# Layer 3 with centring, gamma and constants folded ahead, and a new order of the last stage on four engines

**Profiler page.** The page is one execution under the profiler, slowest core; times in us unless marked ns, Lnnn a source line. Parts: engine busy times, 40 slices in busy tenths (PEclk is TensorE's granted clock), DMA queues, the critical chain, the costliest instruction groups (busy, mean ns, idle before and its releaser), DMA issues. The chain is left out here.

```text
span 298.9 us, 8081 instructions; the slowest of 8 cores (283.2 to 298.9 us)
## 1 busy us (share of the span) xinstructions
PE 275.0 (92%) x2095; PEld 255.9 (86%) x2095; DVE 217.4 (73%) x1055; ACT 210.6 (70%) x798; POOL 92.0 (31%) x211
## 2 busy tenths in 40 slices
PE   5799999999999999999999968998999989969774
PEld 4599998999898999999999957898999988968653
DVE  2489999999898998898999853455555557661852
ACT  1579897998899999999988753654646544527631
POOL 4245434447464644353443210000000003022630
PEclk9689999999999999999999995999999999979968
DMA  5987001211100000000000000000000000000002
GB/s 131 220 220 180 3 1 37 50 27 43 27 4 0 3 4 0 4 0 4 0 3 1 2 1 1 2 0 6 19 2 22 0 14 10 0 3 3 0 18 60
DMA packets 18911, 8.45 MB, mean 28 GB/s; under 512 B 4373, under 2 KB 18856, under 8 KB 18856
## 3 DMA queue, kind: packets, MB, share of 16 engines
q1 hardware_dynamic: 17892, 7.35, 10.2%
q10 hardware_dynamic: 964, 0.46, 0.6%
HBM read 6.37 MB, written 1.05 MB: 25 GB/s over the span
## 5 line engine op out<-in xcount | busy, mean ns | idle before, releaser
L1114 PE MATMUL bank<-xa_s,w_t 128*128 128x128 f32 x384 | 68.9, 287 | 0.7 <-DVE pre_s L855 0.3
L1114 PEld LDWEIGHTS bank<-xa_s,w_t 128*128 128x128 f32 x384 | 57.7, 200 | 2.3 <-DVE pre_s L855 0.8
L491 POOL TENSOR_TENSOR zw_s<-z_s,w_s 128x128 f32<-128x128 f32 x64 | 29.2, 456 | 67.4 <-ACT z_s L588 67.2
L1114 PE MATMUL bank<-w_s,w_t 128*128 128x128 f32 x258 | 43.9, 293 | 0.0
L1114 PEld LDWEIGHTS bank<-w_s,w_t 128*128 128x128 f32 x258 | 33.8, 191 | 1.5 <-DVE w_s L869 0.2
L602 ACT ACTIVATE h_a<-x_res,rs_a 128x128 f32<-128x128 f32 x64 | 30.8, 482 | 5.2 <-DVE rs_a L822 5.2
L700 ACT ACTIVATE r<-bank 128x128 f32<-128x128 f32 x40 | 11.1, 278 | 31.2 <-PE bank L1114 31.2
L849 DVE SCALAR_TENSOR_TENSOR hn_s<-bank,bcol,r_s 128x128 f32<-128x128 f32 x64 | 22.3, 349 | 11.1 <-ACT r_s L579 6.5
L1114 PE MATMUL bank<-m_s,w_t 128*128 128x128 f32 x126 | 27.3, 299 | 0.1
L457 POOL TENSOR_TENSOR rs_a<-rs_a,mhalf 128x2 f32<-128x2 f32 x32 | 25.6, 799 | 2.5
L1157 PE MATMUL bank<-pick,h_a 128*128 128x128 f32 x128 | 25.2, 280 | 0.0
(11 more groups left out here) (193 smaller groups left out, 760.7 us busy)
## 6 DMA issues: line engine op xcount, KB each, us to landing
x_res<-in_x_dram SPq DMA_DIRECT2D x15, 256.0 KB, 6.8
adj_s<-in_adj_dram SPq DMA_DIRECT2D x4, 128.0 KB, 7.2
adjn_scr<-low_s SPq DMA_DIRECT2D x1, 512.0 KB, 4.1
out_dram<-o_s SPq DMA_DIRECT2D x4, 128.0 KB, 2.1
h_own<-h_rows SPq DMA_DIRECT2D x24, 16.0 KB, 1.8
x_res<-in_x_dram SPq DMA_DIRECT2D x2, 128.0 KB, 3.5
w<-in_L_gnn_W_dram SPq DMA_DIRECT2D x2, 128.0 KB, 2.2
w_nat<-in_L_gnn_W_ih_dram ACTq DMA_DIRECT2D x1, 192.0 KB, 4.9
```

What stands on the lines that cost most here:

```text
L491: g_.tensor_tensor(zw_s[:, :], z_s[:, :], w_s[:, t % 2, :], ALU.mult).then_inc(zo_done, 1)
L1114: return mm(out_, l, r, start=start, stop=True, skip_group_check=True)
```

**Timings so far.**

- median of 3 runs: 300.3 us (300.03 to 302.35)
- the profiled execution: 300.87 us, span 298.9 us on core 3
- spans of cores 0 to 7: 289.3, 289.1, 293.6, 298.9, 283.2, 289.9, 295.3, 294.6 us
- granted clock of cores 0 to 7: 0.987, 0.987, 0.983, 0.960, 0.992, 0.964, 0.994, 0.976
- busy, core 3: PE 275.0 us (92%), VectorE 217.4 (73%), ScalarE 210.6 (70%), GpSimd 92.0 (31%)

**Task.**

```python
def _L2_gnn_ref(x, adj, eps, W1, b1, W2, b2):
    aggregated = jnp.einsum('bnm,bmd->bnd', adj, x)
    h = (1.0 + eps) * x + aggregated
    h = jax.nn.relu(h @ W1 + b1)          # 128 -> 256
    return h @ W2 + b2                    # 256 -> 128

def _L3_gnn_ref(x, adj, W_rel, b_rel, W_root, ln_gamma, ln_beta):
    mu = jnp.mean(x, axis=-1, keepdims=True)
    var = jnp.mean(jnp.square(x - mu), axis=-1, keepdims=True)
    h = (x - mu) * jax.lax.rsqrt(var + 1e-5) * ln_gamma + ln_beta
    agg = jnp.einsum('bij,bjh->bih', adj, h)
    conv = jnp.einsum('bkh,ho->bko', agg, W_rel) + b_rel + jnp.einsum('bkh,ho->bko', h, W_root)
    return x + jax.nn.relu(conv)

# the end of reference()
h = jnp.maximum(_layernorm(x, axis=-1), 0.0)
x = x + _L2_gnn_ref(h, adj, ...)
h = jnp.maximum(_layernorm(x, axis=-1), 0.0)
x = x + _L3_gnn_ref(h, adj, ...)
```

**Patch.** The three preparations `fold_weights` (ScalarE, VectorE, PE) and `fold_constants` (GpSimd) work in the rounds: W_rel and W_root get gamma on their rows, and the mean over rows is taken out of them by a product with a matrix of -1/128 (`wrc`); beta and b_rel become one column each, and with the row sums of the adjacency they make a constant for each graph (`const_t`). In the last stage layer 3 then turns relu(x - mean) instead of the normalised tile, multiplies with `wrc`, scales both halves of the product with one factor per node (`scale_y`), and adds the constant by a turn onto the bank of the convolution (`constants`). b2 is added to x by GpSimd instead of by a turn on PE. The additions of eps move from GpSimd to VectorE, x3h moves to GpSimd for pairs 0 and 1, and the orders of all four engines are new. `bConv` is banks 0, 1, 7 and 2. Where the diff has "..." some of the left out lines are the old functions and lists, which stand in the listing above.

```diff
+            def fold_constants(t):
+                if t == FOLD_AT - 52:
+                    g_.memset(avg[:, :], -1.0 / P).then_inc(s_fold0, 1)
+                    g_.memset(brel_col[:, 0:1], 0.0).then_inc(s_fold0, 1)
...
             def r3(i):
                 def step(p):
-                    mv, rs = two(mv3[:, i, :, :], p), two(rs3[:, i, :, :], p)
-                    pool.wait_ge(q_mv[i], 2 * p + 2)
-                    g_.tensor_tensor(rs[:, :, 0:1], mv[:, :, 1:2], epsc[:, 0:2].rearrange("p (a b) -> p a b", b=1),
-                                     ALU.add).then_inc(q_ve[i], 1)
+                    rs = two(rs3[:, i, :, :], p)
                     pool.wait_ge(q_ve[i], p + 1)
                     g_.tensor_tensor(rs[:, :, 1:2], rs[:, :, 0:1], mhalf[:, 0:2].rearrange("p (a b) -> p a b", b=1),
                                      ALU.pow).then_inc(q_rs[i], 1)
                 return step
+            def x2_b2(p):
+                pool.wait_ge(q_h2, 2 * p + 2)
+                g_.tensor_tensor(x_two(p), x_two(p), b2_bc[:, :].rearrange("p (a n) -> p a n", a=1).to_broadcast([P, 2, P]),
+                                 ALU.add).then_inc(q_x2b, 1)
+            def rstd_h3_x(p):
+                pool.wait_ge(q_rs[1], p + 1)
+                pool.wait_ge(q_h3, 2 * p + 2)
+                g_.tensor_tensor(two(rh3_s, p), two(h3_s, p), two(rs3[:, 1, :, 1:2], p).to_broadcast([P, 2, P]),
+                                 ALU.mult).then_inc(q_rh3, 1)
+            def x3h(p):
+                pool.wait_ge(q_rh3, p + 1)
+                g_.tensor_tensor(x_two(p), x_two(p), two(rh3_s, p), ALU.add).then_inc(q_x3h, 1)
+            pool.wait_ge(s_wload3, 16 * NW3)
             rstd2, rstd3, rstd_h3 = r3(0), r3(1), r3(2)
...
+            in_order([(rstd2, 0), (rstd2, 1), (rstd2, 2), (rstd2, 3), (x2_b2, 0), (x2_b2, 1), (x2_b2, 2), (x2_b2, 3),
+                      (rstd3, 0), (rstd_h3_x, 0), (x3h, 0), (rstd3, 1), (rstd_h3_x, 1), (rstd_h3, 0), (rstd3, 2), (x3h, 1),
+                      (rstd_h3, 1), (rstd3, 3), (rstd_h3, 2), (rstd_h3, 3)])
...
+            def fold_weights(t):
+                if t == FOLD_AT:
+                    act.wait_ge(s_wload3, 16 * NW3)
+                    act.wait_ge(s_wt_sb, 10)
+                    a.activation(wrr_g[:, :, :].rearrange("p c n -> p (c n)"), wrr[:, :, :].rearrange("p c n -> p (c n)"), ACT.Copy,
+                                 scale=bcol[:, 14:15]).then_inc(s_gamma, 1)
+                i = t - FOLD_AT - 3
+                if 0 <= i < NP:
+                    act.wait_ge(s_fold, 2)
+                    act.wait_ge(s_rows_ps, i + 1)
+                    a.activation(flat(two(const_t, i)), bPrep[:, 0:2 * P], ACT.Identity,
+                                 scale=beta_cols[:, 0:1], bias=beta_cols[:, 1:2]).then_inc(s_rows, 1)
...
+            def norm2(g):
+                act.wait_ge(q_nm[0], g // 2 + 1)
+                a.activation(h2_s[:, g, :], x_of(g), ACT.Relu, bias=rs3[:, 0, g, 2:3], scale=rs3[:, 0, g, 1:2]).then_inc(q_h2, 1)
+            def centred3(p):
+                act.wait_ge(q_nm[1], p + 1)
+                for g in (2 * p, 2 * p + 1):
+                    a.activation(h3_s[:, g, :], x_of(g), ACT.Relu, bias=rs3[:, 1, g, 2:3]).then_inc(q_h3, 1)
             def copy_agg(p):
                 act.wait_ge(q_agp, 2 * p + 2)
                 a.activation(flat(two(agg_s, p)), banks[0][:, 0:2 * P], ACT.Copy).then_inc(q_ags, 1)
-            def hidden(p):
+            def hidden(half_of):
+                p, c = divmod(half_of, 2)
                 act.wait_ge(q_hip, p + 1)
-                for c in range(2):
-                    a.activation(hid_s[:, p, c, :], (banks[1], banks[7])[p % 2][:, 2 * c * P:2 * (c + 1) * P], ACT.Relu,
-                                 bias=bcol[:, 12 + c:13 + c]).then_inc(q_his, 1)
...
+                a.activation(hid_s[:, p, c, :], (banks[1], banks[7])[p % 2][:, 2 * c * P:2 * (c + 1) * P], ACT.Relu,
+                             bias=bcol[:, 12 + c:13 + c]).then_inc(q_his, 1)
+            def copy_g(p):
+                act.wait_ge(q_h3p, p + 1)
+                a.activation(flat(two(g3_s, p)), banks[3][:, 0:2 * P], ACT.Copy).then_inc(q_g3, 1)
+            def scale_y(p):
                 act.wait_ge(q_y1p, p + 1)
-                a.activation(two(y1_s, p), banks[4 + p % 2][:, :].rearrange("p (j c n) -> p j c n", j=2, c=2)[:, :, 0, :],
-                             ACT.Copy).then_inc(q_y1, 1)
...
+                act.wait_ge(q_rs[2], p + 1)
+                for j in range(2):
+                    a.activation(y_s[:, 2 * p + j, :, :].rearrange("p c n -> p (c n)"), banks[4 + p % 2][:, 2 * j * P:2 * (j + 1) * P], ACT.Copy,
+                                 scale=rs3[:, 2, 2 * p + j, 1:2]).then_inc(q_y1, 1)
+            in_order([(norm2, 0), (norm2, 1), (norm2, 2), (copy_agg, 0), (norm2, 3), (norm2, 4), (copy_agg, 1), (norm2, 5),
+                      (hidden, 0), (hidden, 1), (hidden, 2), (copy_agg, 2), (norm2, 6), (hidden, 3), (norm2, 7),
+                      (hidden, 4), (hidden, 5), (centred3, 0), (copy_agg, 3), (copy_g, 0), (centred3, 1), (hidden, 6),
+                      (hidden, 7), (centred3, 2), (copy_g, 1), (scale_y, 0), (copy_g, 2), (centred3, 3), (scale_y, 1),
+                      (copy_g, 3), (scale_y, 2), (scale_y, 3)])
...
+            def fold_weights(t):
+                if t == FOLD_AT + 2:
+                    dve.wait_ge(s_fold_ps, 1)
+                    v.tensor_tensor(wrc[:, :, :].rearrange("p c n -> p (c n)"), wrr_g[:, :, :].rearrange("p c n -> p (c n)"),
+                                    bPrep[:, 0:2 * P], ALU.add).then_inc(s_fold, 1)
+                    dve.wait_ge(s_fold0, 2)
+                    v.tensor_tensor(beta_cols[:, :], brel_col[:, :], bPrep[:, 2 * P:2 * P + 2], ALU.add).then_inc(s_fold, 1)
...
+            def var_eps(i):
                 def step(p):
-                    mv, rs = two(mv3[:, i, :, :], p), two(rs3[:, i, :, :], p)
-                    dve.wait_ge(q_rs[i], p + 1)
-                    v.scalar_tensor_tensor(out=rs[:, :, 2:3], in0=mv[:, :, 0:1], scalar=-1.0, in1=rs[:, :, 1:2],
-                                           op0=ALU.mult, op1=ALU.mult).then_inc(q_nm[i], 1)
+                    dve.wait_ge(q_mv[i], 2 * p + 2)
+                    v.tensor_scalar(two(rs3[:, i, :, 0:1], p), two(mv3[:, i, :, 1:2], p), LN_EPS, None, ALU.add).then_inc(q_ve[i], 1)
                 return step
+            def mean_rstd2(p):
+                dve.wait_ge(q_rs[0], p + 1)
+                v.scalar_tensor_tensor(out=two(rs3[:, 0, :, 2:3], p), in0=two(mv3[:, 0, :, 0:1], p), scalar=-1.0,
+                                       in1=two(rs3[:, 0, :, 1:2], p), op0=ALU.mult, op1=ALU.mult).then_inc(q_nm[0], 1)
+            def minus_mean3(p):
+                dve.wait_ge(q_mv[1], 2 * p + 2)
+                v.tensor_scalar(two(rs3[:, 1, :, 2:3], p), two(mv3[:, 1, :, 0:1], p), -1.0, None, ALU.mult).then_inc(q_nm[1], 1)
+            def var_eps_h3(p):
+                dve.wait_ge(q_mv[2], 2 * p + 2)
+                dve.wait_ge(q_ve[1], p + 1)
+                v.scalar_tensor_tensor(out=two(rs3[:, 2, :, 0:1], p), in0=two(rs3[:, 1, :, 0:1], p), scalar=LN_EPS,
+                                       in1=two(mv3[:, 2, :, 1:2], p), op0=ALU.mult, op1=ALU.add).then_inc(q_ve[2], 1)
             def x3(p):
                 dve.wait_ge(q_w2p, p + 1)
-                dve.wait_ge(q_h2, 2 * p + 2)
+                dve.wait_ge(q_x2b, p + 1)
                 v.tensor_tensor(x_two(p), x_two(p), half((banks[2], banks[6])[p % 2])[:, 0:2, :], ALU.add).then_inc(q_x3, 1)
             def x3h(p):
-                dve.wait_ge(q_h3, 2 * p + 2)
-                v.tensor_tensor(x_two(p), x_two(p), two(h3_s, p), ALU.add).then_inc(q_x3h, 1)
...
+                dve.wait_ge(q_rs[1], p + 1)
                 for g in (2 * p, 2 * p + 1):
-                    v.tensor_scalar(n3_s[:, g, :], h3_s[:, g, :], mv3[:, 2, g, 0:1], rs3[:, 2, g, 1:2], ALU.subtract,
-                                    ALU.mult).then_inc(q_n3, 1)
+                    dve.wait_ge(q_h3, g + 1)
+                    ins = v.scalar_tensor_tensor(out=x_of(g), in0=h3_s[:, g, :], scalar=rs3[:, 1, g, 1:2], in1=x_of(g),
+                                                 op0=ALU.mult, op1=ALU.add)
+                ins.then_inc(q_x3h, 1)
             def finish_a(p):
                 dve.wait_ge(q_cvp, p + 1)
-                v.tensor_tensor(two(cb_s, p), banks[4 + p % 2][:, :].rearrange("p (j c n) -> p j c n", j=2, c=2)[:, :, 1, :],
-                                brel_bc[:, :].rearrange("p (a n) -> p a n", a=1).to_broadcast([P, 2, P]), ALU.add).then_inc(q_cb, 1)
+                v.tensor_tensor(two(cb_s, p), y_s[:, 2 * p:2 * p + 2, 1, :], half(bConv[p])[:, 0:2, :], ALU.add).then_inc(q_cb, 1)
             def finish_b(p):
                 dve.wait_ge(q_cb, p + 1)
...
             stats2, stats3, stats_h3 = spread3(0, x_of, q_x2, True), spread3(1, x_of, q_x3, True), spread3(2, h3_of, q_h3, False)
```

(124 more changed lines are left out.)

9 lines of the change are left out of this document (removed).

**Outcome.** Change in run time: -1.6%.

The changed kernel takes 295.25 us (294.31 to 296.24), the kernel before in the same comparison 300.16 us (299.15 to 302.35). The ratio is 0.9843, with a 95% interval of 0.9801 to 0.9886: faster by 4.9 us. The forecast time was 295.0 us.

A forecast was written before the change was run, and what follows sets the result against it. The prediction held that no one engine bounds the last stage, where engines hand small tiles to each other. It summed 300.3 - 1.3 - 3 - 2 + 1.2 + 0.8 to 295.0 us, range 291.5 to 299.0.

The forecast's parts named there:

- the place: The change acts in the last stage, on the slowest core between about 264 us and the span's end at 298.9 us.
- The stage is bound by hand-offs between engines, not by one engine: Last stage, 277 to 286 us: no one engine bounds it; PE, VectorE and ScalarE hand small tiles to each other.
- Six fewer filler products move the front up by 1.3 us: Last stage: six of eight keep_busy products go, so its front moves up by about 1.3 us.
- A pair's path shortens by 3 us: Last stage: the turned relu(x - mean) waits for no power and normalising h3 goes; some 3 us gained per pair's path.
- 1.2 us is lost to more ScalarE work and to the orders slipping: Eight wide ScalarE scalings replace four copies, GpSimd gets additions, four orders slip against the hand schedule: 1.2 us lost.
- The clock stays up, 2 us: Last stage: with fewer gaps the clock should stay up, so wide products avoid slow running; 2 us gained.
- The folding costs 0.8 us: Rounds 64 to 70: five added wide ScalarE passes and about 3 us of PE cost 0.8 us.
- The way to the other side: Low clock at the stage's front, staying: some 10 us lost against 6 gained, 304 us; chance of over 1% slower 0.06.

**Why the prediction was right, and which of its terms were not.**

The prediction said 295.0 us and faster; 295.25 us against 300.16 us was measured (ratio 0.9843, interval 0.9801 to 0.9886). The direction and the place hold, and the time lies between the 291.5 and 299.0 us of its range. That it came within 0.3 us is luck: misses in the terms cancel, and the terms as written, 300.3 - 1.3 - 3 - 2 + 1.2 + 0.8, give 296.0 us and not 295.0 us.

**The main cause.** Layer 3's relu no longer waits for GpSimd's power, and the lists of four engines are arranged so that this freedom is used. Each needs the other. One added wait, that of the relu for the power, with all else as changed, took the kernel from a ratio of 0.9843 to 0.9994, and the last stage from 26.9 to 31.2 us. The new arithmetic with the old lists on all four engines measured 1.0010, and its stage lasts 30.3 us. The folding by itself costs 1.5 us (ratio 1.0051), and all these kernels pay it. With it taken off, the new arithmetic in the old lists is worth 1.2 us, the new lists and arithmetic with the wait left in 1.5 to 1.7 us, and everything together 6.2 us. The interval of each of these ratios is about 1 us to either side, so the values of 1.2 to 1.7 us are hardly clear of noise, while the 6.2 us are. By the last stage in the profiles the contrast is less sharp: 2.5, 1.6 to 2.5 and 5.9 us shorter than before, and about 1 us of each is the clock at the end of the stage, told below. A tile that is ready early gains little if its turn in the lists is late, and an early place in a list does harm if the tile is late. Two corners stay open: no run has the new lists with the old arithmetic, and none has lists made for a relu that waits.

**The stage is bound by hand-offs between engines, not by one engine.** Right: from 277 to 286 us PE was busy 6.15 of 9 us before and 8.89 after. The Trainium skill, "Perfetto Trace Analysis", section "Optimization Strategy", advises to interleave regimes in which different engines are the most contended, and to find what the gaps wait for and make those dependencies start sooner. The traces agree: the changed kernel has the turn and wide product of pair 0 at 278.5 and 279.6 us, ahead of the last x3 at 282.3 us, where the kernel before had its first turn at 280.9 us and its first wide product at 282.2 us, behind all of layer 2 on PE.

**Six fewer filler products move the front up by 1.3 us.** Wrong. The first x3 comes at 10.2 us of the stage before and after, and with eight fillers (`keep_busy`) put back into the changed kernel its stage is 26.5 us, not longer than 26.9. The failed step was to count the time of the fillers as gained and to put what the clock takes back at nothing in the sum. With two of them the mean granted clock between 6 and 16 us of the stage was 0.92, with eight 1.00. In the four cores where it fell to the lower of its two levels after the fifth us, the first x3 comes at 10.8 to 11.0 us, in the other four at 9.4 to 9.9 us. Besides, PE waits for the later relus of layer 2 (1.6 us on core 3 of the changed kernel).

**A pair's path shortens by 3 us, and 1.2 us is lost to more ScalarE work and to the orders slipping.** The mechanism is right, and the size was set too low. In the mean the time from the last x3 to the last output fell from 12.7 to 6.5 us. In cores whose clock stayed up in this stretch it fell from 11.6 to 6.5 us; the new arithmetic in the old lists takes 10.5 us there, so 1.1 of the 5.1 us come with the arithmetic and 4.0 us more with the lists. The orders stood in the sum as a loss; they are half of the cause.

**The clock stays up, 2 us.** Right for the end of the stage, and in part taken back at its front. In four of the eight cores of the kernel before (1, 2, 3 and 7) wide products of the last stretch ran at the lower level (granted clock 0.5), in none of the changed kernel. The view of that tile on core 3, before and after (duration ns min/median/max):

```profile
L1114 PE MATMUL bank<-wrr,g_s x16: 379/631/792, 282.2 to 293.3; 128*128 128x256 f32 x16
```

```profile
L1181 PE MATMUL bank<-wrc,g_s x16: 379/379/382, 279.6 to 286.5; 128*128 128x256 f32 x16
```

The stages of those four cores had a mean of 33.8 us, those of the other four 31.8 us: 2 us for a core that is hit, 1 us in the mean. The slowest core was one of the four. In the changed kernel four cores (1, 3, 4 and 5) had the low level between the fifth and the tenth us of the stage, where no core of the kernel before had it. Their stages last 27.6 us in the mean, those of the other four 26.2 us, so 0.7 us in the mean go back. The Trainium skill, "TensorE: Matmul & The Clock Gate", section "What's actually happening", says that the point at which the clock changes varies from run to run; the eight cores of one execution, which run one program and fell on both sides, agree.

**The folding costs 0.8 us.** Too low: 1.2 us of layer 0 in the changed kernel, 1.5 us with the folding alone. The four constants take ScalarE 0.564 us each, where a plain copy of that size takes 0.39 us; that this is what was missing in the 0.8 us is not shown.

**The way to the other side**, a low clock at the front of the stage that stays: it came at the front, 0.76 from 270 to 277 us on core 3, and did not stay: from 277 us on it was 1.00.

**What to carry to other kernels.**

Take a slow scalar step (here a power, 0.7 us for two columns) off the path of the tile by moving its factor behind the products, and then redo every engine's order in one go. Here the first in the old lists gave 1.2 us, the new lists with the step still on the path 1.5 to 1.7 us, and both 6.2 us; with new lists on two of the four engines the kernel was slower than with four old ones (1.0081 against 1.0010). A wait in a fixed list is priced by what stands behind it: one wait for a 0.7 us power made the last stage 4.3 us longer, because steps of other engines, and behind them the next power, follow it. Filler products are not simply time to be gained; put them back or leave them out in a run before counting them, and look at the clock of every core.

**What the runs showed of the hardware.**

The power on GpSimd is dear for its size: on 128x2 elements it takes 0.70 us in the last stage of the changed kernel (median 0.82 us in the rounds ahead of it), as long as GpSimd's addition of 128x256 elements (0.72 us). On 128x1 elements it takes 0.60 us. The addition of eps to 128x2 elements took GpSimd 0.22 us in the kernel before.

```profile
L542 POOL TENSOR_TENSOR rs<-rs,mhalf 128x2 f32<-128x2 f32 x12 | 8.3, 701 | 16.4 <-DVE rs L1102 16.0 <-DVE rs L1119 0.3
...
L548 POOL TENSOR_TENSOR x_res<-x_res,b_bc 128x256 f32<-128x256 f32 x4 | 2.8, 724 | 2.5 <-ACT h_s L782 2.5
```

A ScalarE operation of 128x256 from PSUM with factor and bias from columns took 0.564 us, the scaling with a factor alone 0.466 us, and a plain copy 0.377 us (0.39 us in the kernel before).
